# Routed tiles of a mixture of experts: the row numbers for the indirect store are copied by VectorE instead of GpSimd

## The edit

VectorE makes the copy of the row numbers of tile k-1 at the end of its step k, behind `take_second`. With it goes the wait for the slot, and a semaphore increment (`r_free`) behind that wait. The wait for the tags (`r_num`) is gone, since VectorE wrote them itself. GpSimd is left with the wait for the number and the result, and the store.

```diff
+        r_free = sem("r_free")
...
-            def take_numbers(t, k):
-                n = k % UNROLL
-                if from_tile(t, k, UNROLL):
-                    pool.wait_ge(s_yg[n], uses(t, k))
-                pool.wait_ge(r_num, t + (k + 1))
-                g.tensor_copy(to_row[:, n:n + 1], tags[:, bass.ds(t + k, 1), 0]).then_inc(r_row, 1)
-
             def send_back(t, k):
...
             def routed(t, k, _):
-
-                if inside(t, k + 1):
-                    take_numbers(t, k + 1)
                 if inside(t, k):
                     send_back(t, k)
 
-            take_numbers(0, 0)
             tile_steps(pool, routed)
...
+            def take_numbers(t, k):
+                n = k % UNROLL
+                if from_tile(t, k, UNROLL):
+                    dve.wait_ge(s_yg[n], uses(t, k))
+                    dve.sem_inc(r_free, 1)
+                v.tensor_copy(to_row[:, n:n + 1], tags[:, bass.ds(t + k, 1), 0]).then_inc(r_row, 1)
+
...
                 if inside(t, k - 1):
                     take_second(t, k - 1, experts[k])
+                    take_numbers(t, k - 1)
```

## What the kernel has to compute

```python
gates = xf @ rW + rb
topk_vals, topk_idx = jax.lax.top_k(gates, TOP_K)
topk_probs = jax.nn.softmax(topk_vals, axis=-1)
onehot = topk_idx[:, :, None] == jnp.arange(NUM_EXPERTS)[None, None, :]
w = jnp.sum(topk_probs[:, :, None] * onehot, axis=1)
h = _gelu(jnp.einsum('td,edh->eth', xf, W1) + b1[:, None, :])
y = jnp.einsum('eth,ehd->etd', h, W2) + b2[:, None, :]
moe = jnp.einsum('te,etd->td', w, y)
return (shared + moe).reshape(B, L, D)
```

## Baseline

| | before |
|---|---|
| time, median of 3 runs | 210.72 us (210.64 to 211.15) |
| profiled execution: its time, its span | 210.69 us, 208.8 us |
| busy share of the span: TensorE, VectorE, ScalarE, GpSimd | 81%, 68%, 53%, 59% |
| L460, GpSimd indirect store, x39 | 38.5 us busy, 986 ns each |
| L453, GpSimd copy of the row numbers, x39 | 10.8 us busy, 276 ns each |
| last indirect store in the chain that ended last | 2.99 us of DMA, from 190.38 us |
| TensorE, VectorE, GpSimd busy in 150 to 160 us | 10.00, 6.96, 7.61 us |

### One profiled run, no edit

One profiled execution on the slowest core, in us unless ns is written; L12 is line 12 of the kernel. 1 busy time (PEld: TensorE's weight loads), 2 busy tenths in 40 slices (PEclk: granted clock), 3 DMA queues, 4 the chain that ended last, 5 costly groups with the idle time before them and its releaser, 6 DMA issues.

```text
span 208.8 us, 5098 instructions
## 1 busy us (share of the span) xinstructions
PE 170.1 (81%) x1372; PEld 127.9 (61%) x1372; DVE 142.6 (68%) x580; ACT 109.9 (53%) x297; POOL 122.5 (59%) x164
## 2 busy tenths in 40 slices
PE   0542766679949999999991499999999999998993
PEld 0221554566535445544430399999999999993582
DVE  2999999999997755789303287667776777630073
ACT  2290523456724553344331078888888888875200
POOL 3535357866447884878776007677777777775000
PEclk9999999996987999999997579999999999999999
DMA  6938992001002121011331222222222223100683
GB/s 193 342 123 248 357 394 106 25 27 30 27 25 67 63 78 38 16 51 51 91 99 53 57 48 65 74 76 76 71 76 80 67 57 87 42 28 9 202 284 117
DMA packets 22528, 20.98 MB, mean 100 GB/s; under 512 B 3112, under 2 KB 17756, under 8 KB 22514
## 3 DMA queue, kind: packets, MB, share of 16 engines
q1 hardware_dynamic: 17568, 14.76, 23.3%
q0 software_dynamic: 2272, 4.24, 6.3%
q10 hardware_dynamic: 2674, 1.83, 2.8%
HBM read 13.87 MB, written 6.35 MB: 97 GB/s over the span
## 4 chain that ended last, share of the span: by engine, by line
PE 38%; POOL 24%; DVE 14%; issue 14%; DMA 7%; SPq 1%; POOLq 0%; ACT 0%; DVEq 0%
POOL expert_rows L407 15%; PE psY L1222 9%; PE psG L1222 9%; POOL gd L372 3%; PE psU L1209 2%; PE psU L1210 2%; PE psU L1208 2%; DMA w_raw<-expert_results 2%; POOL rstd L378 2%; DVE stats L651 2%; DMA expert_results<-pq,to_row 1%; DMA fst<-in_first 1%; POOL rows L383 1%; PE psT L1194 1%; DMA expert_rows<-rows,pos 1%
## 5 line engine op out<-in xcount | busy, mean ns | idle before, releaser
L460 POOL DMA_INDIRECT expert_results<-pq,to_row x39 | 38.5, 986 | 21.7 <-issue 11.3
L407 POOL DMA_INDIRECT expert_rows<-rows,pos x32 | 35.9, 1121 | 10.5 <-issue 8.8
L522 ACT ACTIVATE hs<-psU,par 128x512 f32<-128x512 f32 x32 | 21.8, 687 | 23.1 <-PE psU L1087 23.0
L583 ACT ACTIVATE hs<-psU,b_now 128x128 f32<-128x128 f32 x80 | 22.8, 368 | 14.8 <-PE psU L1210 14.6
L972 DVE COPY gs<-w1hl 128x1024 f16 x39 | 18.1, 463 | 10.5 <-issue 9.5
L1222 PE MATMUL psY<-gd,hs 128*128 128x128 f32 x160 | 22.2, 282 | 0.0
L1103 PE MATMUL psY<-hs,w_raw 128*128 128x512 f32 x42 | 21.6, 604 | 0.0
L1222 PE MATMUL psG<-gd,hs 128*128 128x128 f32 x152 | 21.0, 282 | 0.0
L981 DVE COPY gd<-w_raw 128x512 f32 x39 | 18.5, 475 | 2.0 <-PE psG L1222 1.0
L1222 PEld LDWEIGHTS psY<-gd,hs 128*128 128x128 f32 x160 | 19.4, 192 | 0.0
L1222 PEld LDWEIGHTS psG<-gd,hs 128*128 128x128 f32 x152 | 18.5, 192 | 0.0
(11 more groups left out here) (228 smaller groups left out, 458.4 us busy)
## 6 DMA issues: line engine op xcount, KB each, us to landing
w_raw<-in_w SPq DMA_DIRECT2D x20, 256.0 KB, 6.6
xg<-expert_rows SPq DMA_DIRECT2D x39, 65.0 KB, 1.8
mtab<-modulation SPq DMA_DIRECT2D x8, 256.0 KB, 5.8
w_raw<-expert_results SPq DMA_DIRECT2D x8, 256.0 KB, 4.7
x_sb<-in_x SPq DMA_DIRECT2D x4, 256.0 KB, 5.9
rows<-rows SPq DMA_DIRECT2D x8, 128.0 KB, 2.2
out<-w_raw ACTq DMA_DIRECT2D x8, 128.0 KB, 1.9
expert_results<-pq,to_row POOLq DMA_INDIRECT x39
```

The source lines that it names most:

```text
L407: g.indirect_dma_start(rows_dram, bass.IndirectOffsetOnAxis(ap=pos[:, n:n + 1], axis=0), rows[:, i, k, :], None).then_inc(s_sent, 16)
L460: g.indirect_dma_start(back_dram, bass.IndirectOffsetOnAxis(ap=to_row[:, n:n + 1], axis=0), yg[:, n, :], None, bounds_check=T * TOPK - 1, ...
L522: s.activation(hs[:, u % 4, :], sharedU[u % 2][:], ACT.Gelu, bias=p_("b1")[:, r:r + 1], scale=1.0 / WSCALE).then_inc(act_done, 1)
L583: last = s.activation(hs[:, n, ch * P:ch * P + P], routedU[n][:, ch * P:ch * P + P], ACT.Gelu, bias=b1_now[:, n, ch:ch + 1], scale=1.0 / W ...
```

## Expected

The prediction took TensorE, one second layer every 1.73 us, to bound the kernel between 120 and 187 us. It added boundary stalls of 1.4 to 2.7 us, less 0.1, and predicted 212.1 us, range 210.3 to 214.8.

## Timing with the edit

Change in run time: +0.79%.

The changed kernel took 212.34 us in the median of 10 executions (211.76 to 213.97), the kernel before 211.12 us beside it: a ratio of 1.0079, 95% interval 1.0049 to 1.011. Measured once more on another occasion, beside 23 executions of the kernel before, it was 1.0053 (1.0031 to 1.0076). The change makes the kernel slower, by 0.5 to 0.8 per cent on the two occasions.

The account below looks back on a forecast made before the run.

Parts of the forecast that it names:

- TensorE bounds the routed tiles, and GpSimd's copy costs nothing there: Between 120 and 187 us TensorE runs without a gap, 1.73 us per tile; GpSimd's copy and store fit inside that.
- The wait for the slot is the price, and the turn of the loop is where it can't be made up: VectorE must see the store of four tiles before landed; at the loop's boundary only 0.6 us is spare, the copy taking 0.2.
- VectorE would wait on most tiles: At its new copy in the loop, VectorE probably waits on most tiles for a store to land, by 0.2 to 1.7 us.
- Half of nine turns of the loop would stall: TensorE stalls at about half of nine loop boundaries: 4.5 x 0.3 to 0.6 = 1.4 to 2.7 us.
- the forecast's own scale: At a loop boundary, a landing of 3.2 us costs nothing, one of 3.8 us stalls TensorE by 0.6 us.
- its own sum: Over the whole kernel: boundary stalls of 1.4 to 2.7 us, less 0.1 us for the last stores.
- The last stores would gain 0.1 us: At the very end GpSimd's copies delay the last stores a little; removing them gains an estimated 0.1 us.
- The strongest way to the other side: Stores land in about 3 us, VectorE never delays TensorE, last stores start a little earlier: 210.3 us; chance of faster 0.12.

## Review

### Why the forecast came out, and which of its steps did not

The main cause: the change put the wait for an earlier store's landing on VectorE, which works in order and feeds TensorE. One store, the third tile's, lands about 4 us after its start. VectorE stood still for it for 1.28 us, then for another 1.50 us at the turn of the loop, and TensorE, which had worked without a gap, lost 1.31 us (3.04 us from one second layer to the next instead of 1.73). That is about three quarters of the 1.7 us by which the profiled span grew (208.8 to 210.5). With the same wait and copy placed one step later, where the store has landed, the kernel took 1.0011 times the time of before, against 1.0053 for the change on the same chip.

- **TensorE bounds the routed tiles, and GpSimd's copy costs nothing there.** This held. GpSimd's busy time fell from 122.5 to 112.5 us and the loop gained nothing; four stores still followed each other in 6.92 us (from 149.37 to 156.29), which is TensorE's pace.
- **The wait for the slot is the price, and the turn of the loop is where it can't be made up.** This held. With the wait put on VectorE alone, without the copy, TensorE stopped for 1.47 us at the same place; with an extra copy on VectorE and no wait it did not stop at all (ratio 0.9962, 0.9921 to 1.0004).
- **VectorE would wait on most tiles, as a store takes some 3.0 to 4.6 us to land.** This step failed. The forecast had two figures: the one store that something had been seen to wait for (4.56 us from store to copy), and the last store, which it called undisturbed (2.99 us). Both were exceptions, with a large instruction packet beside them: 36 of 39 stores land in 2.1 to 2.4 us, and in the steady part of the loop the copy comes 2.74 us or more behind the start of the store it needs (the forecast had 2.81, which was right). VectorE waited once, not on most tiles.
- **Half of nine turns of the loop would stall, by 0.3 to 0.6 us each, 1.4 to 2.7 us in all.** The number of stalls and their size were both wrong, and the errors cancel: it was one stall of 1.3 us. By the forecast's own scale (a landing of 3.2 us costs nothing, one of 3.8 us costs 0.6) the one landing of 3.95 us should have cost 0.75 us. The scale left out that the loads at the turn of the loop start only after the wait: VectorE's idle time there was 1.50 us, against 1.13 to 1.16 at the next six turns, which is some 0.35 of the 0.56 us by which the scale falls short. The time forecast, 212.1 us against 212.34 measured, is therefore better than its argument, and that is luck. Nor does it follow from its own sum, which gives 212.0 to 213.3 us from the 210.72 of before; it lies at the low end, for which no reason is given. When the wait was made 1.73 us tighter, stalls behind eight turns of the loop did appear, nine gaps of 6.6 us in all, and the ratio rose to 1.0385: that is the picture the forecast had of the change itself.
- **The last stores would gain 0.1 us.** They did not. The last store started 1.19 us later, as the stall would have it, and landed 3.41 us after its start instead of 2.99, so the reading back began 1.6 us later. These 0.42 us are most of what the stall leaves of the span's growth. A large instruction packet ran beside that store in both traces, for 0.96 us before and 1.38 after, which is the same 0.42 us. The changed kernel profiled again had a packet of 0.96 us there, so the longer packet belongs to that execution and not to the change.
- **The strongest way to the other side, stores landing in about 3 us throughout, was nearly the case.** All but two landed in under 3 us, and one of those two was enough.

Why the third tile's store is late can be read from the seven profiles of this kernel and its variants, though no run moved the cause on purpose. In all seven a 16,384-byte instruction packet starts between 130.2 and 131.5 us, within 2.3 us of that store's start, takes 0.9 to 1.6 us, and this store lands after 3.3 to 4.4 us. The last of the sixteen arrivals follows the end of that packet by 1.10 to 1.13 us in six profiles and by 1.28 in the seventh, whenever the packet ended. The last store has such a packet beside it in six profiles, and lands 1.03 us after the packet's end in each, 3.0 to 3.4 us after its own start. In the seventh, the kernel with an extra copy on VectorE and no wait, the packet had run before that store started, and the store landed in 2.09 us. A packet of 8,192 bytes runs near the third tile's store as well, but the landing does not follow it: it comes 1.5 to 2.4 us behind that packet's end. So the late landing goes with the large packet; by what way the packet holds up one or two of the sixteen arrivals is not shown.

The Trainium skill, in "Runtime: NRT & Kernel Launch", section "Instruction fetch mechanics", says that an engine's instruction memory is refilled in blocks of 16 KiB over a DMA queue and that a taken branch outside the blocks held forces a fetch. The trace agrees as far as the packet goes: 16,384 bytes, once during the first turn of the loop (at 130.84 us) and not again before 192.57. Whether a branch called for it no run here shows. The Trainium skill, in "DMA: Bandwidth & Descriptors", section "Why a DMA increments its semaphore by 16 and not by 1", says that only the full 16 means that all data has landed, as the DMA engines finish independently. The trace agrees: the third tile's store had its first arrival 2.10 us after its start, like any other, and its last at 3.95.

### What to carry to other kernels

Before a wait for a DMA is moved to another engine, ask who stands behind that engine in line: a wait that cost 0.27 us unseen on GpSimd cost TensorE 1.3 us when VectorE made it. Compare the room of the wait with the latest landing in the trace and not with the usual one, and place it so that the latest fits: here one step of 1.73 us later was enough. And when a single wait in a trace gives the only figure for a duration, remember that it was seen because it was long.

### What the runs showed of the hardware

Indirect stores of 128 rows of 512 bytes to DRAM landed evenly before and after the change: 36 of 39 in 2.1 to 2.4 us from the start of the GpSimd instruction, 0.98 us of which is the instruction itself. With a 16,384-byte instruction packet beside it the third tile's store took 3.3 to 4.4 us in all seven profiles, and its last arrival came 1.10 to 1.28 us after the end of that packet; the last store took 3.0 to 3.4 us with such a packet (1.03 us after its end, six times) and 2.09 us without one. VectorE passed the delay on with the turn of the loop added: 1.28 us of waiting and the loads at the turn left its turned rows ready at 135.73 us, and TensorE had waited 1.14 us when it started on them.
